# State scan without drives or weight splits on GpSimd, and with all packed weights unpacked ahead of it

## The edit

GpSimd makes no drives and no weight splits any more; VectorE does all sixteen drives and, at the ends of states 10 to 13, the four splits. The copies of B on ScalarE go away. All seven pieces left after the attention (10 to 16) are unpacked ahead of the scan: 10, 11 and 12 behind the convolution, 13 to 16 after the moments of one token tile each in the second norm. Words and scales have three slots instead of two, and the shifted words are written over the words. The norm write of a tile in states 10 to 13 stands at the end of its state, after the weight split, instead of ahead of the next state's scan.

```diff
-UNPACK_BESIDE = {n: FT + n for n in range(DOWN_PIECES)}
+SLOTS = 3
...
-        if i >= 2:
-            sp.wait_ge(k.f_w_ok, i - 1)
+        s = i % SLOTS
+        if i >= SLOTS:
+            sp.wait_ge(k.f_w_ok, i - SLOTS + 1)
...
+    words = k.f_words[:, s, 0:n]
     if stage in (None, 0):
-        dve.wait_ge(k.f_piece_in[s], i // 2 * 32 + 32)
-        nc.vector.tensor_scalar(k.f_top[:, s, 0:n], k.f_words[:, s, 0:n], k.f_shift[:, 0:1], FP4_TO_F16,
+        dve.wait_ge(k.f_piece_in[s], i // SLOTS * 32 + 32)
+        nc.vector.tensor_scalar(words, words, k.f_shift[:, 0:1], FP4_TO_F16,
                                 ALU.logical_shift_left, ALU.arith_shift_right).then_inc(k.f_top_ok, 1)
...
-ON_POOL = (2, 4, 6, 8, 10)
 STATES = 3
+UNPACK_BEFORE = range(UNPACK_IN_STEPS, PIECES - NT)
+UNPACK_MIXING = range(PIECES - NT, PIECES)
...
-        if n + 1 in ON_POOL:
-            drive_b(n + 1)
...
-    for i in range(UNPACK_IN_STEPS, FT):
+    for i in UNPACK_BEFORE:
         unpack(k, dve, i)
 
     for lt in range(NT + 1):
...
             norm_moments(k, dve, 1, lt)
+            unpack(k, dve, UNPACK_MIXING[lt])
         if lt > 0:
             norm_write(k, dve, 1, lt - 1, lt - 1)
...
     def drive(n):
 
-        if n in ON_POOL:
-            return
         plan.wait_full(dve, ("B", n))
...
     for n in range(DS):
-        for tt in finished(n - 1):
-            norm_write(k, dve, 2, tt, tt)
         scan(n)
...
         if n + 1 < DS:
             drive(n + 1)
-        if n in UNPACK_BESIDE:
-            unpack(k, dve, UNPACK_BESIDE[n])
         for tt in finished(n):
             add_residual(tt)
+        linear_weights_low(k, dve, n)
+        for tt in finished(n):
+            norm_write(k, dve, 2, tt, tt)
...
     for n in range(DS):
-        drive(n + 1)
         for tt in finished(n):
             pool.wait_ge(k.f_square_ok, tt + 1)
...
-        linear_weights_low(k, pool, n)
...
-LOW_AT = {9 + c: c for c in range(NE)}
+LOW_AT = {10 + c: c for c in range(NE)}
```

More of the change, by code:

```diff
@@ L769, in unpack_plan @@
     k.f_down = k.buffer("f_down", 64 * KB, [P, FT * E], F32)
-    k.f_words, k.f_top, k.f_scales = k.buffers(44 * KB, 64 * KB, ("f_words", [P, 2, PIECE], I32),
-                                               ("f_top", [P, 2, PIECE], I32), ("f_scales", [P, 2, PIECE], F16))
+    k.f_words, k.f_scales = k.buffers(44 * KB, 64 * KB, ("f_words", [P, SLOTS, PIECE], I32),
+                                      ("f_scales", [P, SLOTS, PIECE], F16))
     (k.f_shift_in, k.f_top_ok, k.f_bits_ok, k.f_w_ok, k.flags_in) = k.sems(
         "f_shift_in", "f_top_ok", "f_bits_ok", "f_w_ok", "flags_in")
-    k.f_piece_in = [k.new_sem(f"f_piece_in{i}") for i in range(2)]
+    k.f_piece_in = [k.new_sem(f"f_piece_in{i}") for i in range(SLOTS)]
 def unpack_loads(k, sp, which):
@@ L780, in unpack_loads @@
     for i in which:
-        if i >= 2:
-            sp.wait_ge(k.f_w_ok, i - 1)
[L783 to L786, removed]
+        s = i % SLOTS
+        if i >= SLOTS:
+            sp.wait_ge(k.f_w_ok, i - SLOTS + 1)
+        sp.dma_start(k.f_words[:, s, :], k.d["f_words"][i, :, None, :].broadcast_to([P // 8, 8, PIECE])).then_inc(
+            k.f_piece_in[s], 16)
+        sp.dma_start(k.f_scales[:, s, :], k.d["f_scales"][i:i + 1, :].broadcast_to([P, PIECE])).then_inc(
+            k.f_piece_in[s], 16)
 def unpack(k, dve, i, stage=None):
-    nc, s = k.nc, i % 2
+    nc, s = k.nc, i % SLOTS
     to = (k.f_w[:, i * PIECE:(i + 1) * PIECE] if i < FT else
@@ L800, in unpack @@
         dve.wait_ge(k.f_top_ok, i + 1)
-        nc.vector.tensor_scalar(k.f_top[:, s, 0:n], k.f_top[:, s, 0:n], FP4_MASK, None,
-                                ALU.bitwise_and).then_inc(k.f_bits_ok, 1)
+        nc.vector.tensor_scalar(words, words, FP4_MASK, None, ALU.bitwise_and).then_inc(k.f_bits_ok, 1)
     if stage in (None, 2):
         dve.wait_ge(k.f_bits_ok, i + 1)
-        nc.vector.scalar_tensor_tensor(to, k.f_top[:, s, 0:n].bitcast(F16)[:, ::2], F4_SCALE, k.f_scales[:, s, 0:n],
+        nc.vector.scalar_tensor_tensor(to, words.bitcast(F16)[:, ::2], F4_SCALE, k.f_scales[:, s, 0:n],
                                        ALU.mult, ALU.mult).then_inc(k.f_w_ok, 1)
@@ L865, in scan_plan @@
     k.s_log = k.buffer("s_log", 118 * KB, [P, NE, S], F32)
-    k.s_drive_b = k.buffer("s_drive_b", 185 * KB, [P, 2, S], F32)
     k.s_y = k.buffer("s_y", 189 * KB, [P, NE, OWN], F32)
@@ L870, in scan_plan @@
      k.s_min_ok, k.s_poly_ok, k.s_dt_ok, k.s_zeroed_ok, k.s_du_ok, k.s_dtu_ok, k.s_decay_ok, k.s_state_ok,
-     k.s_drive_b_ok, k.s_pool_drive_ok, k.s_added_ok, k.f_square_ok, k.f_sq_eps_ok, k.f_inv_rms_ok) = k.sems(
+     k.s_added_ok, k.f_square_ok, k.f_sq_eps_ok, k.f_inv_rms_ok) = k.sems(
         "s_w_ok", "s_pads_ok", "s_sel_ok", "s_a_exp_ok", "s_a_ok", "s_cut_ok", "s_log_cut_ok",
@@ L874, in scan_plan @@
         "s_max_ok", "s_ln_ok", "s_min_ok", "s_poly_ok", "s_dt_ok", "s_zeroed_ok", "s_du_ok", "s_dtu_ok",
-        "s_decay_ok", "s_state_ok", "s_drive_b_ok", "s_pool_drive_ok", "s_added_ok", "f_square_ok",
+        "s_decay_ok", "s_state_ok", "s_added_ok", "f_square_ok",
         "f_sq_eps_ok", "f_inv_rms_ok")
@@ L1036, in scan_scalar @@
     act.wait_ge(k.s_a_ok, 1)
[L1038 to L1044, removed]
     for n in range(DS):
@@ L1159, in scan @@
         dve.wait_ge(k.s_decay_ok, n + 1)
[L1160 to L1163, removed]
+        plan.wait_released(dve, ("B", n))
         nc.vector.tensor_tensor_scan(flat, k.s_decay[:, n % 2].rearrange("p t l -> p (t l)"), flat, 0.0, ALU.mult,
@@ L1286, in linear_loads @@
         sp.dma_start(k.l_raw[c][:], k.d["l_w"][:, c, :]).then_inc(k.l_w_in[c], 16)
-    sp.wait_ge(k.s_pool_drive_ok, len(ON_POOL))
     sp.dma_start(k.l_out_bias[:], k.d["l_out_bias"].broadcast_to([P, E])).then_inc(k.l_out_bias_in, 16)
@@ L1308, in linear_weights_high, with linear_weights_low @@
     k.nc.scalar.copy(k.l_w_hi[c][:], k.l_raw[c][:]).then_inc(k.l_w_hi_ok, 1)
-def linear_weights_low(k, pool, n):
+def linear_weights_low(k, dve, n):
     c = LOW_AT.get(n)
@@ L1314, in linear_weights_low @@
         return
-    pool.wait_ge(k.l_w_hi_ok, c + 1)
-    k.nc.gpsimd.tensor_tensor(k.l_w_lo[c][:], k.l_raw[c][:], k.l_w_hi[c][:].bitcast(F32),
+    dve.wait_ge(k.l_w_hi_ok, c + 1)
+    k.nc.vector.tensor_tensor(k.l_w_lo[c][:], k.l_raw[c][:], k.l_w_hi[c][:].bitcast(F32),
                               ALU.subtract).then_inc(k.l_w_lo_ok, 1)
@@ L1436, in linear_gpsimd @@
     nc, plan = k.nc, k.l_plan
-    pool.wait_ge(k.s_pool_drive_ok, len(ON_POOL))
     nc.gpsimd.memset(k.l_ones[:], 1.0).then_inc(k.l_ones_ok, 1)
@@ L1759, in _ @@
             sp.dma_start(k.l_bias[:], d["l_bias"]).then_inc(k.l_bias_in, 16)
-            unpack_loads(k, sp, range(UNPACK_IN_STEPS + 2))
+            unpack_loads(k, sp, range(UNPACK_IN_STEPS + SLOTS))
             scan_loads(k, sp)
-            unpack_loads(k, sp, range(UNPACK_IN_STEPS + 2, PIECES))
+            unpack_loads(k, sp, range(UNPACK_IN_STEPS + SLOTS, PIECES))
             linear_loads(k, sp)
```

## The computation

```python
# step 3: feed-forward layer with 4-bit weights, rows of the result scaled to rms 1
w_gu   = FP4_LUT[nibbles(gate_up_packed)] * scales      # [2816, 512]
w_down = FP4_LUT[nibbles(down_packed)] * scales         # [512, 1408]
gate, up = split(x @ w_gu.T)
y = (silu(gate) * up) @ w_down.T
x = layernorm(x + y / sqrt(mean(y*y) + 1e-6))
# step 4: linear attention x = layernorm(x + linear_attention(x))
# step 5: selective state scan over the context, 512 channels x 16 states,
# independent of x but for the gate at its end
for l in range(512):
    state = state * exp(dt[:, l, None] * A) + (dt[:, l] * u[:, l])[:, None] * B[l][None, :]
    y[:, l] = (state * C[l]).sum(-1)
x = layernorm(x + (y + D * u) * silu(x as gate))
```

## Baseline

| | us |
|---|---|
| median of three runs | 566.38 |
| profiled execution, its own time | 567.34 |
| its span on the slowest core, which the page shows | 565.8 |
| TensorE / VectorE / ScalarE / GpSimd busy | 448.9 / 422.0 / 248.2 / 231.5 |
| VectorE busy within 241 to 319 us (state 0 to the start of state 6) | 76.7 of 78 |
| TensorE busy in the same stretch | 55.2 of 78, granted clock 0.82 |
| one state scan on VectorE, 16 in all | 4.70 mean; 4.42 where it is shortest, 6.50 where longest |
| one drive on VectorE (128x2048) / on GpSimd | 2.28 / 6.45 mean |
| one read-out on VectorE (128x1024) | 1.22 |
| mask step of a piece (line 801), in states 0, 2, 4 / states 1, 3 / piece 10 | 4.83 / 2.66 / 0.69 |
| residual, moments (two steps), norm write of a tile, where shortest | 0.75, 0.69, 0.18, 0.55 |
| norm write in states 11 to 13 | 3.56 |

### One profiled run, no edit

The page is one execution under the profiler, slowest core; times in us unless marked ns, Lnnn a source line. Parts: engine busy times, 40 slices in busy tenths (PEclk is TensorE's granted clock), DMA queues, the critical chain, the costliest instruction groups (busy, mean ns, idle before and its releaser), DMA issues.

```text
span 565.8 us, 6911 instructions; the slowest of 8 cores (559.0 to 565.8 us)
## 1 busy us (share of the span) xinstructions
PE 448.9 (79%) x2072; PEld 298.5 (53%) x2072; DVE 422.0 (75%) x421; ACT 248.2 (44%) x429; POOL 231.5 (41%) x146
## 2 busy tenths in 40 slices
PE   2799988988888988994857796992159975599995
PEld 2478876666665425442323332440048853599994
DVE  1566559987855948999999988788997858636543
ACT  2534366764563435383525294522112652153430
POOL 0064436764551135051515296987726535100001
PEclk9989979999799978996969797996559988599998
DMA  7700043452242200002230330000003501243500
GB/s 207 248 1 2 0 112 86 118 121 71 57 115 90 56 1 0 1 0 58 55 94 18 94 130 0 19 0 0 0 1 105 193 0 48 100 188 123 214 1 37
DMA packets 11668, 39.11 MB, mean 69 GB/s; under 512 B 2016, under 2 KB 2400, under 8 KB 10352
## 3 DMA queue, kind: packets, MB, share of 16 engines
q1 hardware_dynamic: 11632, 38.67, 22.5%
HBM read 38.14 MB, written 0.52 MB: 68 GB/s over the span
## 4 chain that ended last, share of the span: by engine, by line
PE 39%; DVE 27%; issue 14%; POOL 10%; ACT 5%; DMA 3%; SPq 1%; DVEq 1%; POOLq 0%; ACTq 0%
PE psum L109 8%; PE psum L111 8%; PE psum L110 8%; DVE s_state L1164 5%; DVE f_top L801 4%; POOL l_w_lo L1316 3%; PE psum L364 3%; DVE s_state L1152 3%; POOL s_state L1225 3%; PE psum L942 2%; POOL f_inv_rms L1236 2%; DVE s_state L1172 2%; ACT r_p L556 2%; DVE s_exp L1127 2%; PE psum L438 1%
## 5 line engine op out<-in xcount | busy, mean ns | idle before, releaser
L898 PE MATMUL psum<-f_xT,f_w 128*128 128x512 f32 x176 | 84.2, 637 | 2.1 <-ACT f_xT L1029 2.1
L1164 DVE TENSOR_TENSOR_SCAN s_state<-s_decay,s_state 128x2048 f32<-128x2048 f32 x16 | 75.2, 4702 | 6.2 <-POOL s_state L1225 5.8
L1241 POOL TENSOR_TENSOR s_y<-s_y,s_state 128x1024 f32<-128x1024 f32 x16 | 38.7, 2419 | 93.9 <-DVE s_state L1172 93.9
L741 POOL TENSOR_TENSOR r_p<-r_p,r_inv_sum 128x768 f32<-128x768 f32 (+3 forms) x32 | 50.0, 1576 | 29.7 <-DVE r_inv_sum L680 29.2
L898 PEld LDWEIGHTS psum<-f_xT,f_w 128*128 128x128 f32 x176 | 35.1, 204 | 46.7 <-issue 46.7
L138 POOL TENSOR_TENSOR var_eps<-mean_var,ln_eps 128x1 f32<-128x1 f32 x20 | 6.7, 333 | 126.6 <-DVE mean_var L131 126.6
L921 PE MATMUL psum<-s_bc,s_sel_r 64*128 64x512 f32 x32 | 15.9, 530 | 50.7 <-DVE s_state L1172 49.2
L1050 ACT ACTIVATE s_decay<-s_dt,s_a 128x511 f32<-128x511 f32 x64 | 40.9, 710 | 23.9 <-DVE s_state L1164 23.8
L556 ACT ACTIVATE r_p<-psum,r_neg_max 128x384 f32<-128x384 f32 (+3 forms) x64 | 33.3, 527 | 30.8 <-DVE r_neg_max L661 18.4
L910 PE MATMUL psum<-f_down,f_hT 128*128 128x512 f32 x88 | 41.4, 626 | 0.0
L921 PEld LDWEIGHTS psum<-s_bc,s_sel_r 64*128 64x128 f32 x32 | 6.3, 205 | 65.2 <-issue 65.1
(11 more groups left out here) (192 smaller groups left out, 1146.3 us busy)
## 6 DMA issues: line engine op xcount, KB each, us to landing
w_raw<-in_w_chunks SPq DMA_DIRECT2D x8, 1536.0 KB, 6.5
f_words<-in_f_words SPq DMA_DIRECT2D x17, 512.0 KB, 5.2
f_scales<-in_f_scales SPq DMA_DIRECT2D x17, 256.0 KB, 5.3
r_raw<-in_wqkv SPq DMA_DIRECT2D x3, 1024.0 KB, 12.3
l_raw<-in_l_w SPq DMA_DIRECT2D x4, 768.0 KB, 8.3
x<-in_x SPq DMA_DIRECT2D x4, 256.0 KB, 5.7
r_raw_o<-in_wout SPq DMA_DIRECT2D x1, 1024.0 KB, 13.6
l_wo_raw<-in_l_wo SPq DMA_DIRECT2D x1, 1024.0 KB, 6.2
```

Of the source, the lines that this page charges most:

```text
L741: nc.gpsimd.tensor_tensor(p, p, k.r_inv_sum[:, u % 2, :, None].broadcast_to([P, 2, cols]), ALU.mult).then_inc(k.r_p_ok, 1)
L898: done = nc.tensor.matmul(plan.psum((what, t)), k.f_w[:, col:col + P], k.f_xT[:, c, :], start=c == 0, stop=c == NE - 1)
L1164: nc.vector.tensor_tensor_scan(flat, k.s_decay[:, n % 2].rearrange("p t l -> p (t l)"), flat, 0.0, ALU.mult, ALU.add).then_inc(k.s_state_o ...
L1241: nc.gpsimd.tensor_tensor(k.s_y[:], k.s_y[:], k.s_state[:, n % STATES, :, BEFORE:], ALU.add).then_inc(k.s_added_ok, 1)
```

## A guess before measuring

The prediction took VectorE to bound the kernel where the change acts: +14.5 us ahead of state 0, -30.5 in states 0 to 9 and -8.5 in states 10 to 13 gave -24.5, so 542 us, range 536 to 549.

## On the chip

Faster: a run takes 3.5% less time than it did.

The changed kernel takes 547.25 us (median of 8 runs, 546.72 to 549.09) against 566.94 us (median of 8 runs) of the kernel before, timed beside it: 19.7 us less. The ratio is 0.9647 (95% interval 0.9624 to 0.9671). Two more executions of it on record took 547.05 and 552.86 us; with them the median stays 547.25. The profiled execution took 546.72 us, and its slowest core spans 545.2 us.

What follows compares the result with a forecast made beforehand.

Steps and rivals of the forecast that it cites:

- VectorE paces this part: State scan: VectorE busy almost without a gap sets the time; TensorE needs only about 8.0 us a state.
- state 0 would start 14.5 us later: Ahead of the scan: added pieces cost VectorE 15.7 us, little more than 1 us filling waits; start 255.5 instead of 241.0.
- the rival, 587 us: TensorE stays at its lower clock, states last 15 us, kernel ends near 587 us; slower by over 0.2% given chance 0.04.
- states 0 to 9 would take 84 us: In the scan: 84 us instead of 114.5, 30.5 us less, the added drives included.
- the price of a state, 8.42 us: In the scan: duration of a state with VectorE's own drive, a hidden product and no unpacking, read from 318.58 to 327.00.
- states 10 to 13 would take 49 us: Late scan states: 12.2 us each, together 49 instead of 57.3 us, 8.5 us less.
- the split on VectorE covers the wait for GpSimd: States 10 to 13: a weight split of 1.7 us on VectorE hides the wait for GpSimd ahead of the 0.55 us norm write.
- the pieces that the prediction lists for a state: States 10 to 13: scan 4.42, wait 0.17, read-out 1.22, drive 2.28, residual and moments 1.6, split 1.7, norm write 0.55 us.
- what follows state 14 stays: Behind state 14: time as before, no change.
- the sum said 24.5: Whole kernel: the three stretches' changes add to 24.5 us less, all on the chain, giving 542 us.

## Afterwards

### Why the prediction came out as it did

The main cause of the 19.7 us is that GpSimd's five drives no longer hold VectorE up. With them alone moved to VectorE, states 0 to 9 took 100.8 us instead of 114.5 and states 10 to 13 took 55.4 instead of 57.35: 15.6 us, although VectorE got 11.4 us of drives to do. ScalarE's copies of B go with the drives and were not tested apart from them; in the trace GpSimd's drives follow its adds without a wait for a copy. What GpSimd's drives had cost is in the trace of the kernel before: three mask steps of 4.83 us and two of 2.66 instead of 0.69 (16.4 us), the scale step of the half piece of 2.65 instead of 0.69 us (2.0), waits of 2.72 and 3.05 us ahead of the scans of states 8 and 10, and 2.1 us more in the scan of state 8: 26.3 us up to the scan of state 10, against 11.4. That leaves 14.9 where 13.7 was measured; the rest are small times beside GpSimd's adds, which now fall on every state (a shift step of 0.95 us instead of 0.75, the scan of state 9 of 4.86 instead of 4.54). The two 2.66 us mask steps belong to the drives as well: GpSimd's add to y stood beside them because VectorE skipped its drive there, and with the drives moved they take 0.69 us.

The second part is the weight splits: on VectorE they brought 4.4 us (states 10 to 13 in 51.0 us; with the splits put back on GpSimd, 55.4). The third, unpacking ahead of the scan, brought nothing: with the pieces put back into the scan, state 0 started 16.4 us sooner and the states took 15.3 us longer, 1.1 us to the good of the old place by the medians, less than the cores differ, and the whole times do not part the two either.

What the drives and the pieces are worth depends on the order in which they are moved. With the drives put back on GpSimd and the pieces ahead of the scan, states 0 to 13 took 11.8 us longer than in the changed kernel (9.9 and 1.9), where the same move brought 15.6 us with the pieces still in the scan. So as long as GpSimd made drives, taking the pieces out of the scan would have brought some 2 us, as an estimate from these stretches: 19.2 less in states 0 to 9 (114.5 against 95.3) for 16.8 more ahead of them.

Point by point:

- That VectorE paces this part, and that TensorE does not once VectorE is faster: right. VectorE was busy for 84.22 of the 85.42 us of states 0 to 9, and a state lasted as long as its steps on VectorE, 8.56 us. TensorE took 7.13 us for a tile pair, and in these states its granted clock was 0.96 of full speed instead of 0.85.
- That state 0 would start 14.5 us later: right on the slowest core, and 2.3 us short in the median of the cores. From the convolution to state 0 it was 14.4 us more on the slowest core (60.76 to 75.14), and 16.8 us more in the median of the cores (58.35 to 75.13). In the median 15.0 us of it lies ahead of the step behind which TensorE waits. The other 1.8 us comes behind it, and the prediction had no term for it: TensorE had been idle for 17.8 us, its four dt products ran at a granted clock of 0.50, the lower level (1.2 GHz), and took 7.16 us where 4.8 to 6.6 us were seen before, and the four VectorE steps that follow them started 1.71 us apart instead of 1.43. On the core that had been slowest the products had taken 6.61 us and the four steps had stood 1.71 us apart already, so there only 0.55 us came on top. That the number held on this core is in part luck.
- That TensorE might stay at its lower clock after the longer idle time, so that a tile pair takes twice 7.13 us and sets the pace (the rival, 587 us): it did not. The lower clock was there in the dt products, but the first tile pair took 7.11 us on four cores and 8.80 on the other four, and in states 0 to 9 the pairs took 7.13.
- That states 0 to 9 would take 84 us: 85.45. The step that was off is the price of a state, 8.42 us. It was read from a state ahead of whose scan GpSimd's add had ended; with an add behind each read-out that still runs when the scan starts, a scan takes 4.55 us instead of 4.42 and a state 8.56.
- That states 10 to 13 would take 49 us: 51.0, a gain of 6.3 us and not 8.5. The step that failed is that the split on VectorE covers the wait for GpSimd. The split itself held up GpSimd's small add (128x1; 1.58 us beside the split, 0.19 without it), so the write still waited 0.85 us, in each of the four states. A slip hid part of this: the pieces that the prediction lists for a state add up to 11.9 us and not to its 12.2, so by its own terms it would have said 48 us.
- That what follows state 14 stays: within the spread. It is 1.3 us longer in the median of the cores, 0.5 us on the core that had been slowest, and no cause was looked for.

On the slowest cores of the two profiled executions the span went from 565.8 to 545.2 us, 20.6 less where the sum said 24.5. Of the 3.9 us between them 1.4 lie in states 0 to 9, 2.2 in states 10 to 13 and 1.0 behind state 14; ahead of state 0 the forecast was met to 0.1, and the convolution started 0.6 us earlier. The whole times, over several executions, differ by 19.7 us. The direction and the mechanism held.

### What to carry to other kernels

Price work on GpSimd by what it does to VectorE, not by GpSimd's idle time: in this kernel an elementwise instruction on it that started ahead of a scan, a mask step or a norm write (two SBUF inputs, or a tensor_scalar) added its remaining time to that step, here 26 us for 11.4 us of work taken over. Look for VectorE steps of one form with several durations (0.69, 2.66 and 4.83 us here) and lay GpSimd's timeline beside them. Moving work of a bounding engine from one stretch to another that the same engine bounds brought nothing here (some 15 us less in one, some 16 more in the other): look first for idle time that it could fill.

### What was not expected

- The contention works on tiny instructions too: a 128x1 add on GpSimd took 1.58 us beside a 1.76 us split on VectorE and 0.19 us without it, and in the kernel before a 128x1 power took 4.49 us beside a scan and 0.55 where VectorE ran no such step.
- GpSimd's drive of 128x2048 took 4.97 us when it started 0.59 us ahead of the end of a shift step on VectorE, and 8.65 us when it started 4.32 us ahead of the end of a scan. In both cases it ended 4.3 to 4.4 us behind the end of VectorE's step, so it stood still beside that step and was not merely slowed.
- TensorE got a higher clock without a change to its work: the matmul records that fall in states 0 to 9 (173, before 175) took 78.87 us instead of 86.39, at a granted clock of 0.96 instead of 0.85. It was idle for 6.6 us there and for 28.1 before. In state 1 of the kernel before it had been idle for 7.4 us, and the clock of that state was 0.55, against 1.00 in state 0. No run changes the idle time alone, and as VectorE sets the pace of these states, the gain does not come from it.
